# A maximum with zero moved from the third normalisation to the copies that follow it

## The chip, the cores and the metric

The kernel runs on one core of one Trainium2 chip. TensorE (PE) multiplies matrices into PSUM, VectorE (DVE) and ScalarE (ACT) do elementwise passes, GpSimd (POOL) does elementwise passes and issues indirect DMAs, and SyncE (SP) issues the plain DMAs. The metric is the device time of one execution in microseconds; before the change it is 1345.75 us, the median of three runs (1345.01 to 1346.95).

## The reference

Two graph layers, each behind a normalisation over the 128 features of a node and a maximum with zero. All is float32, for 50000 nodes and 12500 edges.

```
h = maximum(layernorm(x), 0)
u = segment_sum(h[src], dst) + segment_sum(e, dst)
out = relu(u @ W1 + b1) @ W2 + b2 + h                # first layer
x = x + layernorm(out) * gamma + beta
h = maximum(layernorm(x), 0)                         # "H1" of the kernel
m = silu(concat(h[src], e) @ mw1 + mb1)
a = segment_sum(m, dst)
x = x + h + silu(concat(h, a) @ uw1 + ub1) @ uw2 + ub2
```

## The kernel before

Work is cut into groups of 896 rows: 7 tiles of 128 rows, so an SBUF tile is 128x896. There are 56 DENSE groups (all nodes), 14 SRC groups (nodes at the source of edges) and 14 DST groups (nodes at their target), 84 in all, numbered q. Their order is written out by `plan` (L50): SRC and DENSE in turn (q 0 to 27), four DENSE, DST and DENSE in turn (q 32 to 59, DST at even q), then DENSE only (q 60 to 83).

The kernel is a software pipeline over ticks. Every engine has a function `step(t)` that it calls for s = -3 or -1 up to the last tick, and what it does for a group at tick s is given by the distance: `s - 5` is the group five ticks back. Part of the ticks are in hardware loops of four, the others straight code. The engines aren't in lockstep: each one goes through its own steps and waits on semaphores that count groups, so POOL's step 51 can run later than DVE's.

For a group q the steps are these.

- Statistics of x on DVE (step q), the factors by a chain of 12 small instructions (`chain`, L1187 to L1219) that serves three groups' normalisations at once and ends with L1218. ACT's step a waits at its head for the chain that DVE runs in its step a + 1.
- ACT, step q: h = Relu of the first normalisation (L942). DVE, step q + 2, adds a row, or for DST the first layer's sum from PSUM. ACT, step q + 2: the second normalisation (L969). Then times gamma, on DVE (L1253) or POOL (L845), and plus x and beta (POOL L842, then DVE L1275), which gives Z.
- ACT, step q + 4: H1 = Relu of the third normalisation of Z (L1021), seven activations into one of two buffers `H1[q % 2]`.
- DENSE groups: PE transposes H1 into PSUM (L1109, step q + 5), DVE copies it to `HT` (L1305, DVE's step q + 6, at the end of the step), PE multiplies it (L1141), ACT takes SiLU (L1004), PE adds up in another PSUM tile a bias, H1 itself as a product with the identity (L1096) and the second product (L1100), and DVE adds Z and gives y (L1298).
- DST groups: SP stores H1; POOL adds Z and H1 (L865, POOL's step q + 5) and SP stores the sum for the update. SRC groups: SP stores H1 for the messages.
- Ahead of a DST group ACT and PE do the first layer's hidden part in four chunks, `hidden(c)`: a product on PE (L1058), Relu on ACT (L955), and an aggregate on PE (L1071). Chunks 0 and 1 fall on the even steps of ACT and PE, chunks 2 and 3 on the odd ones.

Later stages: messages (from tick 64) gather rows of the stored H1 with POOL's indirect DMAs (L914), PE transposes them and ACT copies them (L994); updates (from tick 87) load H1 of DST groups, PE transposes it and DVE copies it (L464), and POOL scatters the new rows to the output (L560).

Of the kernel before, what the change touches and what calls it, by code (L numbers as in the profile page):

```python
# [32 lines left out]
ALU = mybir.AluOpType  # L33
ACT = mybir.ActivationFunctionType
AX_X = mybir.AxisListType.X

P = 128
G = 7
GR = G * P
# [7 lines left out]
SRC, DST, DENSE = "src", "dst", "dense"  # L47


def plan(n_edge_groups, n_dense_groups):  # L50

    first = [SRC, DENSE] * n_edge_groups
    gap = [DENSE] * 4
    second = [DST, DENSE] * n_edge_groups
    rest = [DENSE] * (n_dense_groups - 2 * n_edge_groups - 4)
    kinds = first + gap + second + rest
    lag, ahead = 8, 3
    loops = []
    start = 0
    for part in (first, gap, second, rest):  # L60
        lo, hi = start + lag + (BODY if start == 0 else 0), start + len(part) - ahead
        if part is rest:
            lo, hi = max(lo, start + 4 + 4), min(hi, start + 4 + n_edge_groups)
        if hi - lo >= 2 * BODY:
            lo += (start - lo) % BODY
            loops.append((lo, lo + (hi - lo) // BODY * BODY))
        start += len(part)
    upd = len(kinds) + 3
    lo = upd + 6
    loops.append((lo, lo + (upd + n_edge_groups - lo) // BODY * BODY))  # L70
    return kinds, loops, len(first), len(first + gap + second) + 4, upd
# [18 lines left out]
def gnn_program(nc, x, e, src_t, dst_t, prev_t, keys, after, ident, edge_no, edge_row, w1, b1, w2, b2, gamma, beta,  # L90
# [17 lines left out]
    def is_kind(q, *which):  # L108
        return 0 <= q < NQ and kinds[q] in which
# [8 lines left out]
    def number(q):  # L118
        return count(q, kinds[q]) - 1
# [18 lines left out]
    def ring(q, each=16):  # L138
        return (number(q) // 2 + 1) * each
# [31 lines left out]
    with ctx:  # L171
# [26 lines left out]
        Z = tiles("x1", 4)  # L198
        H1 = tiles("h1", 2)
        ZH = tiles("x1_h1", 2)  # L200
        Y = tiles("y", 2)
        HT = tiles("h1T", 2)
        S1 = tiles("silu", 2)
# [7 lines left out]
        HD = sb("hidden", [P, HC, GR])  # L211
# [19 lines left out]
        UB = sb("UB1", [P, 1])  # L231
        ID = sb("ident", [P, P])
# [26 lines left out]
        PS = [ctx.enter_context(nc.psum_tensor(f"ps{i}", [P, 1024], F32)) for i in range(4)]  # L259
        HALVES = ((0, 512), (512, GR))  # L260
# [10 lines left out]
        def flat(t):  # L271
            return t[:].rearrange("p t d -> p (t d)")
# [55 lines left out]
        h1_done = sem("h1_done")  # L328
        zh_done = sem("zh_done")
# [12 lines left out]
        t_done = sem("t_done")  # L342
# [111 lines left out]
        def update_vector(dve, t):  # L454
            i, n, there = update(t, 2)
            if there:
                dve.wait_ge(ut2_done, i + 1)
                if n == 0:
                    dve.wait_ge(qe_stored[0], 16 * (NG // 2))
                    dve.wait_ge(qe_stored[1], 16 * (NG // 2))  # L460
                    dve.wait_ge(agg_mm, HC * NG)
                else:
                    dve.wait_ge(um_done, i)
                dve.tensor_copy(UHT[n % 2], UPS[n % 2][1][:, 0:GR]).then_inc(uh_done, 1)  # L464
            i, n, there = update(t, 1)
            if there:
                if n >= 1:
                    dve.wait_ge(uq_done, i)
                else:
                    dve.wait_ge(eq_done, NG)  # L470
                dve.tensor_copy(KC[:], KCF[:, bass.ds(i * G, G + 1)]).then_inc(uk_done, 1)
                dve.wait_ge(up_in[n % 2], ring_of(t, 2, 1) * 48)
                if n >= 1:
                    dve.wait_ge(us_done, i)
                dve.wait_ge(uk_done, i + 1)
                equal_tiles(dve, KR[n % 2]).then_inc(uq_done, 1)
            i, n, there = update(t, 3)
            if there:
                dve.wait_ge(uy_mm, i + 1)
                dve.wait_ge(uz_in[n % 4], ring_of(t, 4, 3) * 16)  # L480
                if n >= 2:
                    dve.wait_ge(scattered[n % 2], t.at(lambda q: 16 * G * ((q - UPD0) // 2), 3))
                dve.tensor_tensor(UY[n % 2].rearrange("p t d -> p (t d)"), UPS[n % 2][1][:, 0:GR], flat(MQ[n % 4]),
                                  ALU.add).then_inc(uy_done, 1)
# [337 lines left out]
        def _(pool):  # L822
# [11 lines left out]
            def step(t):  # L834
                s = t.s
# [10 lines left out]
                if is_kind(s + 3, SRC, DST):  # L846
# [8 lines left out]
                    for u in range(G):  # L855
# [1 line left out]
                            out=X[(s + 3) % 4][:, u, :], out_offset=None, in_=x,  # L857
                            in_offset=bass.IndirectOffsetOnAxis(ap=IX[n % 2][:, u:u + 1], axis=0),
                            bounds_check=last_node, oob_is_err=False).then_inc(x_gathered[n % 2], 16)
                if is_kind(s - 5, DST):  # L860
                    n = number(s - 5)
                    pool.wait_ge(h1_done, t.at(lambda q: q + 1, 5))
                    if n >= 2:
                        pool.wait_ge(zh_stored[n % 2], t.at(lambda q: ring(q) - 16, 5))
                    pool.tensor_tensor(ZH[n % 2][:], Z[(s - 5) % 4][:], H1[(s - 5) % 2][:], ALU.add).then_inc(zh_done, 1)  # L865
                if is_kind(s, SRC):

                    n = number(s)
# [60 lines left out]
        def _(act):  # L929
            act.wait_ge(ready, 1)  # L930

            def step(t):
# [55 lines left out]
                if there:  # L988
                    act.wait_ge(mt_done, i + 1)
                    if n < 2:  # L990
                        act.wait_ge(agg_mm, HC * NG)
                    else:
                        act.wait_ge(mm_done, i - 1)
                    act.copy(HD[:, n % 2, :], PS[1][:, 0:GR]).then_inc(mh_done, 1)  # L994

                if is_kind(s + 2, DST):
                    hidden(0, -2)

                if is_kind(s - 5, DENSE):
                    n = number(s - 5)  # L1000
                    act.wait_ge(u_done, t.at(lambda q: number(q) + 1, 5))
                    if n >= 2:
                        act.wait_ge(y_mm, t.at(lambda q: number(q) - 1, 5))
                    act.activation(flat(S1[n % 2]), PS[0][:, 0:GR], ACT.Silu, bias=UB[:, 0:1], scale=1.0).then_inc(silu_done, 1)  # L1004
                if is_kind(s + 1, DST):
                    hidden(3, -1)
                if is_kind(s + 2, DST):
# [2 lines left out]
                if exists(s - 4):  # L1010
                    q = s - 4
                    act.wait_ge(z_done, t.at(lambda q: q + 1, 4))

                    if is_kind(q - 2, DST):
                        act.wait_ge(zh_done, t.at(lambda q: number(q) + 1, 6))
                    if is_kind(q - 2, DENSE):
                        act.wait_ge(y_mm, t.at(lambda q: number(q) + 1, 6))
                    if is_kind(q - 2, SRC, DST):
                        act.wait_ge(h1_stored[q % 2], t.at(lambda q: stores(q, SRC, DST), 6))
                    for u in range(G):  # L1020
                        ins = act.activation(H1[q % 2][:, u, :], Z[q % 4][:, u, :], ACT.Relu,  # L1021
                                             bias=nb[:, 2, u:u + 1], scale=rs[:, 2, u:u + 1])
                    ins.then_inc(h1_done, 1)

                i, n, there = message(t, 3)
                if there:
# [11 lines left out]
        def _(pe):  # L1038
# [9 lines left out]
            def step(t):  # L1048
# [41 lines left out]
                if is_kind(s - 6, DENSE):  # L1090
                    n = number(s - 6)
                    if n >= 1:
                        pe.wait_ge(y_done, t.at(lambda q: number(q), 6))
                    bias(pe, PS[2], 2)
                    for lo, hi in HALVES:
                        pe.matmul(PS[2][:, lo:hi], ID[:], flat(H1[(s - 6) % 2])[:, lo:hi], start=False, stop=False,  # L1096
                                  skip_group_check=True)
                    pe.wait_ge(silu_done, t.at(lambda q: number(q) + 1, 6))
                    for u in range(G):
                        ins = pe.matmul(PS[2][:, u * P:(u + 1) * P], S1[n % 2][:, u, :], U2[:],  # L1100
                                        start=False, stop=True, skip_group_check=True)
                    ins.then_inc(y_mm, 1)
# [81 lines left out]
        def _(dve):  # L1184
# [36 lines left out]
            def step(t):  # L1221
# [60 lines left out]
                if is_kind(s + 2, DST):  # L1282
# [7 lines left out]
                    ins = equal_tiles(dve, KR[n % 2])  # L1290
                    ins.then_inc(eq_done, 1)

                if is_kind(s - 7, DENSE):
                    n = number(s - 7)
                    dve.wait_ge(y_mm, t.at(lambda q: number(q) + 1, 7))
                    if n >= 2:
                        dve.wait_ge(y_stored[n % 2], t.at(lambda q: ring(q) - 16, 7))
                    dve.tensor_tensor(flat(Y[n % 2]), PS[2][:, 0:GR], flat(Z[(s - 7) % 4]), ALU.add).then_inc(y_done, 1)  # L1298

                if is_kind(s - 6, DENSE):  # L1300
                    n = number(s - 6)
                    dve.wait_ge(t_done, t.at(lambda q: number(q) + 1, 6))
                    if n >= 2:
                        dve.wait_ge(u_done, t.at(lambda q: number(q) - 1, 6))
                    dve.tensor_copy(flat(HT[n % 2]), PS[0][:, 0:GR]).then_inc(ht_done, 1)  # L1305
                update_vector(dve, t)

            def meet1():
# [47 lines left out]
```

## Time and profile before

| what | before |
|---|---|
| median of three runs | 1345.75 us |
| profiled execution | 1344.09 us |
| its span in the trace | 1342.3 us |
| busy DVE / POOL / PE / ACT | 1138.8 / 951.3 / 937.1 / 879.1 us |
| mean granted TensorE clock | 0.838 of full speed |

Busy time of an engine is the sum of what its instructions take from start to end in the trace, so it includes time in which an instruction has begun and is held up. In order of time the stages are: SRC and DENSE to about 400 us, DST and DENSE to about 860 us, DENSE and messages to about 1155 us, updates to the end.

### The profile page before, as it was taken

To read this page: it belongs to the slowest core of one execution; us is meant where nothing else is said; L and a number is where in the kernel's file an instruction comes from. 1 tells how busy PE (TensorE), PEld (TensorE's weight loads), DVE (VectorE), ACT (ScalarE), POOL (GpSimd) and SP (SyncE) were. 2 spreads that over 40 slices of the span, in tenths; PEclk is the share of its full clock that TensorE was granted. 3 is DMA by queue.
4 is the path that set the end of the run, shared out by engine and by line. 5 is a ranking of instruction groups with operands and counts; after the bars stand their busy time and mean duration, and the time that the engine had idled before them with its cause. 6 is when DMAs were issued, how large, how long until landed. Compare 5 with 4: busy or idle time off the path is not lost. (4 is left out here: it accounts for less than half of the span.)

```text
span 1342.3 us, 18205 instructions
## 1 busy us (share of the span) xinstructions
PE 937.1 (70%) x4673; PEld 637.7 (48%) x4673; DVE 1138.8 (85%) x2712; ACT 879.1 (65%) x1976; POOL 951.3 (71%) x928
## 2 busy tenths in 40 slices
PE   1236465565568999888888873377878886899990
PEld 1224333333345666555556642144555653477770
DVE  5879989989999889999999999999999999634440
ACT  1577787777668678677787686688777776521220
POOL 7888888888548877888888864578888732017775
PEclk9657768666669999899999995688888887899995
DMA  4545335333533223432332323335564421467740
GB/s 131 87 94 160 104 110 174 102 116 111 175 118 102 80 101 115 147 104 98 104 131 100 126 69 102 121 115 194 156 197 151 158 96 42 155 199 226 249 159 32
DMA packets 72489, 171.52 MB, mean 128 GB/s; under 512 B 19635, under 2 KB 26315, under 8 KB 72418
## 3 DMA queue, kind: packets, MB, share of 16 engines
q1 hardware_dynamic: 53602, 151.21, 34.9%
q0 software_dynamic: 18816, 19.51, 5.4%
q8 instruction: 27, 0.44, 0.1%
q14 instruction: 44, 0.36, 0.1%
HBM read 105.95 MB, written 71.03 MB: 132 GB/s over the span
## 5 line engine op out<-in xcount | busy, mean ns | idle before, releaser
L942 ACT ACTIVATE work<-x_in,minus_mean_rstd,rstd 128x128 f32<-128x128 f32 x588 | 235.1, 481 | 193.1 <-DVE minus_mean_rstd L1218 193.1
L856 POOL DMA_INDIRECT x_in<-in_x,gather_index x196 | 204.3, 1042 | 64.2 <-issue 63.3
L1021 ACT ACTIVATE h<-x,minus_mean_rstd,rstd 128x128 f32<-128x128 f32 x588 | 234.6, 483 | 0.0
L969 ACT ACTIVATE work<-work,minus_mean_rstd,rstd 128x128 f32<-128x128 f32 x588 | 234.4, 481 | 0.0
L1141 PE MATMUL ps<-h1T,UW 128*128 128x512 f32 x224 | 141.4, 771 | 126.5 <-DVE h1T L1305 126.5
L842 POOL TENSOR_TENSOR x_beta<-x_in,beta_row 128x896 f32<-128x896 f32 x84 | 179.0, 2133 | 8.3 <-DVE x L1275 7.2
L281 DVE BATCH_NORM_STATS2 stats<-x_in 128x6 f32<-128x256 f32 x336 | 140.9, 421 | 32.5 <-DMA x_in<-in_x,gather_index 32.5
L1109 PE MATMUL ps<-ident,h 128*128 128x128 f32 x392 | 64.8, 315 | 124.2 <-ACT h L1021 123.8
L1058 PE MATMUL ps<-uT,W 128*128 128x512 f32 x224 | 106.7, 602 | 56.8 <-ACT uT L962 29.6
L845 POOL TENSOR_TENSOR work<-work,gamma_row 128x896 f32<-128x896 f32 x35 | 75.3, 2152 | 96.7 <-ACT work L969 96.7
L1141 PEld LDWEIGHTS ps<-h1T,UW 128*128 128x128 f32 x224 | 53.6, 258 | 187.6 <-DVE h1T L1305 139.3
L281 DVE BATCH_NORM_STATS2 stats<-work 128x6 f32<-128x256 f32 x336 | 140.8, 420 | 0.0
L895 POOL DMA_INDIRECT map_value<-slot_of_node_scratch,map_index x98 | 113.5, 1158 | 29.0 <-issue 29.0
L879 POOL DMA_INDIRECT slot_of_node_scratch<-map_value,map_index x98 | 111.2, 1135 | 27.8 <-issue 27.8
L281 DVE BATCH_NORM_STATS2 stats<-x 128x6 f32<-128x256 f32 x336 | 119.3, 418 | 2.9
L1096 PE MATMUL ps<-h,ident 128*128 128x512 f32 x224 | 118.2, 657 | 0.0
L560 POOL DMA_INDIRECT out<-msg_h,gather_index x98 | 96.0, 980 | 28.2 <-issue 27.0
L1100 PEld LDWEIGHTS ps<-UW,silu 128*128 128x128 f32 x784 | 105.1, 206 | 18.9 <-issue 7.3
L1109 PEld LDWEIGHTS ps<-ident,h 128*128 128x128 f32 x392 | 52.6, 162 | 128.6 <-ACT h L1021 105.2
L1213 DVE SCALAR_TENSOR_TENSOR chain<-chain 128x21 f32<-128x21 f32 x264 | 113.0, 428 | 0.5
L1004 ACT ACTIVATE silu<-ps,UB 128x896 f32<-128x896 f32 x56 | 56.3, 1006 | 76.4 <-PE ps L1141 63.8
L1100 PE MATMUL ps<-UW,silu 128*128 128x128 f32 x784 | 103.6, 287 | 0.0
(111 smaller groups left out, 2083.0 us busy)
## 6 DMA issues: line engine op xcount, KB each, us to landing
x_in<-in_x SPq DMA_DIRECT2D x56, 448.0 KB, 3.7
out<-y SPq DMA_DIRECT2D x56, 448.0 KB, 4.2
key_row<-in_keys SPq DMA_DIRECT2D x28, 448.0 KB, 5.7
e_in<-in_e SPq DMA_DIRECT2D x14, 448.0 KB, 6.0
v_scratch<-v SPq DMA_DIRECT2D x14, 448.0 KB, 5.7
edge_part_scratch<-hidden SPq DMA_DIRECT2D x14, 448.0 KB, 6.4
h_src_scratch<-h SPq DMA_DIRECT2D x14, 448.0 KB, 6.8
v_window<-v_scratch SPq DMA_DIRECT2D x14, 448.0 KB, 4.4
```

Of the source, the lines that this page charges most:

```text
L281: return dve.bn_stats(st[:, which, 2 * j:2 * j + 2, :].rearrange("p t k -> p (t k)"), paired(rows, j))
L842: pool.tensor_tensor(XB[(s - 1) % 4][:], X[(s - 1) % 4][:], each(BT), ALU.add).then_inc(x_beta, 1)
L856: pool.indirect_dma_start(out=X[(s + 3) % 4][:, u, :], out_offset=None, in_=x, in_offset=bass.IndirectOffsetOnAxis(ap=IX[n % 2][:, u:u + 1 ...
L895: pool.indirect_dma_start(out=MV[n % 2][:, u:u + 1], out_offset=None, in_=slot_d, in_offset=bass.IndirectOffsetOnAxis(ap=MX[n % 2][:, u:u ...
L942: ins = act.activation(W[s % 4][:, u, :], X[s % 4][:, u, :], ACT.Relu, bias=nb[:, 0, u:u + 1], scale=rs[:, 0, u:u + 1])
L969: ins = act.activation(W[(s - 2) % 4][:, u, :], W[(s - 2) % 4][:, u, :], ACT.Identity, bias=nb[:, 1, u:u + 1], scale=rs[:, 1, u:u + 1])
L1021: ins = act.activation(H1[q % 2][:, u, :], Z[q % 4][:, u, :], ACT.Relu, bias=nb[:, 2, u:u + 1], scale=rs[:, 2, u:u + 1])
L1096: pe.matmul(PS[2][:, lo:hi], ID[:], flat(H1[(s - 6) % 2])[:, lo:hi], start=False, stop=False, skip_group_check=True)
L1100: ins = pe.matmul(PS[2][:, u * P:(u + 1) * P], S1[n % 2][:, u, :], U2[:], start=False, stop=True, skip_group_check=True)
L1109: ins = pe.transpose(PS[0][:, u * P:(u + 1) * P], H1[(s - 5) % 2][:, u, :], ID[:])
L1141: ins = pe.matmul(PS[0][:, lo:hi], UW[:, 0, :], flat(HT[number(s - 5) % 2])[:, lo:hi], start=True, stop=True)
L1213: ins = dve.scalar_tensor_tensor(out=b, in0=var, scalar=-0.5, in1=a, op0=ALU.mult, op1=ALU.mult)
```

## The change

H1 is stored and kept without the maximum with zero. It is taken instead wherever H1 is read: by ACT in the copy of the transposed rows to HT (which was DVE's), by ACT in the message copy, by DVE in the update's copy, and by DVE in the sum with Z for DST groups, which was POOL's and is now one scalar_tensor_tensor. The output's H1 comes from HT, transposed back on PE into the PSUM sum. On ACT, the copy stands where SiLU stood and SiLU goes to the end of the step. The loop of the DENSE-only stage begins later, which leaves too few ticks for it, so ticks 68 to 75 become straight code. In the diff the block removed with `pool.` is in POOL's step, and the block added with `scalar_tensor_tensor` is in DVE's step, behind the statistics and `equal_tiles` and ahead of y's add.

```diff
-            lo, hi = max(lo, start + 4 + 4), min(hi, start + 4 + n_edge_groups)
+            lo, hi = max(lo, start + 4 + 8), min(hi, start + 4 + n_edge_groups)
...
-                dve.tensor_copy(UHT[n % 2], UPS[n % 2][1][:, 0:GR]).then_inc(uh_done, 1)
+                dve.tensor_scalar(UHT[n % 2], UPS[n % 2][1][:, 0:GR], 0.0, None, ALU.max).then_inc(uh_done, 1)
...
-                if is_kind(s - 5, DST):
-                    n = number(s - 5)
-                    pool.wait_ge(h1_done, t.at(lambda q: q + 1, 5))
-                    if n >= 2:
-                        pool.wait_ge(zh_stored[n % 2], t.at(lambda q: ring(q) - 16, 5))
-                    pool.tensor_tensor(ZH[n % 2][:], Z[(s - 5) % 4][:], H1[(s - 5) % 2][:], ALU.add).then_inc(zh_done, 1)
...
-                    act.copy(HD[:, n % 2, :], PS[1][:, 0:GR]).then_inc(mh_done, 1)
+                    act.activation(HD[:, n % 2, :], PS[1][:, 0:GR], ACT.Relu).then_inc(mh_done, 1)
 
                 if is_kind(s + 2, DST):
                     hidden(0, -2)
+
+                if is_kind(s - 5, DENSE):
+                    n = number(s - 5)
+                    act.wait_ge(t_done, t.at(lambda q: number(q) + 1, 5))
+                    if n >= 2:
+                        act.wait_ge(y_mm, t.at(lambda q: number(q) - 1, 5))
+                    act.activation(flat(HT[n % 2]), PS[0][:, 0:GR], ACT.Relu).then_inc(ht_done, 1)
+                if is_kind(s + 1, DST):
+                    hidden(3, -1)
+                if is_kind(s + 2, DST):
+                    hidden(1, -2)
+
+                if exists(s - 4):
+                    q = s - 4
+                    act.wait_ge(z_done, t.at(lambda q: q + 1, 4))
+
+                    if is_kind(q - 2, DST):
+                        act.wait_ge(zh_done, t.at(lambda q: number(q) + 1, 6))
+                    if is_kind(q - 2, DENSE):
+                        act.wait_ge(t_done, t.at(lambda q: number(q) + 1, 6))
+                    if is_kind(q - 2, SRC, DST):
+                        act.wait_ge(h1_stored[q % 2], t.at(lambda q: stores(q, SRC, DST), 6))
+                    for u in range(G):
+                        ins = act.activation(H1[q % 2][:, u, :], Z[q % 4][:, u, :], ACT.Identity,
+                                             bias=nb[:, 2, u:u + 1], scale=rs[:, 2, u:u + 1])
+                    ins.then_inc(h1_done, 1)
...
                     act.activation(flat(S1[n % 2]), PS[0][:, 0:GR], ACT.Silu, bias=UB[:, 0:1], scale=1.0).then_inc(silu_done, 1)
...
-                    for lo, hi in HALVES:
-                        pe.matmul(PS[2][:, lo:hi], ID[:], flat(H1[(s - 6) % 2])[:, lo:hi], start=False, stop=False,
-                                  skip_group_check=True)
+                    for u in range(G):
+                        pe.matmul(PS[2][:, u * P:(u + 1) * P], HT[n % 2][:, u, :], ID[:], is_transpose=True,
+                                  start=False, stop=False, skip_group_check=True)
...
+                if is_kind(s - 5, DST):
+                    n = number(s - 5)
+                    dve.wait_ge(h1_done, t.at(lambda q: q + 1, 5))
+                    if n >= 2:
+                        dve.wait_ge(zh_stored[n % 2], t.at(lambda q: ring(q) - 16, 5))
+                    dve.scalar_tensor_tensor(out=ZH[n % 2][:], in0=H1[(s - 5) % 2][:], scalar=0.0, in1=Z[(s - 5) % 4][:],
+                                             op0=ALU.max, op1=ALU.add).then_inc(zh_done, 1)
+
...
-                if is_kind(s - 6, DENSE):
-                    n = number(s - 6)
-                    dve.wait_ge(t_done, t.at(lambda q: number(q) + 1, 6))
-                    if n >= 2:
-                        dve.wait_ge(u_done, t.at(lambda q: number(q) - 1, 6))
-                    dve.tensor_copy(flat(HT[n % 2]), PS[0][:, 0:GR]).then_inc(ht_done, 1)
```

## Rows read from the trace of the kernel before

**Rows 1.** The page, part 1: busy us (share of the span) and instructions by engine.
```profile
PE 937.1 (70%) x4673; PEld 637.7 (48%) x4673; DVE 1138.8 (85%) x2712; ACT 879.1 (65%) x1976; POOL 951.3 (71%) x928
```

**Rows 2.** Groups of instructions: line, engine, form, count | busy us, mean ns | idle before.
```profile
L856 POOL DMA_INDIRECT x_in<-in_x,gather_index x196 | 204.3, 1042 | 64.2 <-issue 63.3 <-ACT h L1021 0.9
...
L1275 DVE TENSOR_TENSOR x<-work,x_beta 128x896 f32<-128x896 f32 x84 | 90.0, 1072 | 0.0
...
L1032 ACT ACTIVATE v<-ps 128x896 f32<-128x896 f32 x14 | 12.7, 906 | 3.9 <-PE ps L1167 3.9
```

**Rows 3.** DVE in order of time: start us, us, engine line operation.
```profile
675.11 0.18 DVE L1205 TENSOR_SCALAR chain<-stats 128x21 f32<-128x21 f32 x1
675.32 6.20 DVE L1207 TENSOR_SCALAR chain<-chain 128x21 int32<-128x21 int32 x1
...
685.85 0.16 DVE L1218 SCALAR_TENSOR_TENSOR minus_mean_rstd<-stats,rstd 128x21 f32<-128x21 f32 x1
...
688.70 1.08 DVE L1305 COPY h1T<-ps 128x896 f32<-128x896 f32 x1
689.69 0.18 DVE L1205 TENSOR_SCALAR chain<-stats 128x21 f32<-128x21 f32 x1
...
691.83 2.46 DVE L1213 SCALAR_TENSOR_TENSOR chain<-chain 128x21 f32<-128x21 f32 x1
...
697.57 0.16 DVE L1218 SCALAR_TENSOR_TENSOR minus_mean_rstd<-stats,rstd 128x21 f32<-128x21 f32 x1
...
703.67 0.17 DVE L1205 TENSOR_SCALAR chain<-stats 128x21 f32<-128x21 f32 x1
```

**Rows 4.** POOL in order of time, from 675 us.
```profile
675.17 2.10 POOL L865 TENSOR_TENSOR x_h<-x,h 128x896 f32<-128x896 f32 x1
...
679.39 2.09 POOL L845 TENSOR_TENSOR work<-work,gamma_row 128x896 f32<-128x896 f32 x1
...
704.03 2.09 POOL L865 TENSOR_TENSOR x_h<-x,h 128x896 f32<-128x896 f32 x1
```

**Rows 5.** ACT in order of time, one even step; in brackets idle time before.
```profile
686.04 2.80 ACT L942 ACTIVATE work<-x_in,minus_mean_rstd,rstd 128x128 f32<-128x128 f32 x7 [4.99 <-DVE minus_mean_rstd L1218]
...
692.24 0.99 ACT L955 ACTIVATE hidden<-ps,B 128x896 f32<-128x896 f32 x1
...
696.00 2.79 ACT L1021 ACTIVATE h<-x,minus_mean_rstd,rstd 128x128 f32<-128x128 f32 x7
```

**Rows 6.** PE in order of time, from 689 us.
```profile
689.69 1.77 PE L1058 MATMUL ps<-uT,W 128*128 128x512 f32 x4 [2.27 <-ACT uT L962]
691.29 1.67 PE L1141 MATMUL ps<-h1T,UW 128*128 128x512 f32 x4
...
704.13 0.55 PE L411 MATMUL ps<-bias_parts,ones 3*128 3x512 bf16 x2
...
713.29 1.73 PE L1071 MATMUL ps<-W,hidden 128*128 128x128 f32 x14
...
718.64 3.07 PE L1058 MATMUL ps<-uT,W 128*128 128x512 f32 x4 [3.62 <-ACT uT L962]
```

**Rows 7.** DVE in order of time: chain ends of steps 37, 57, 59, and step 58's start.
```profile
481.18 0.17 DVE L1218 SCALAR_TENSOR_TENSOR minus_mean_rstd<-stats,rstd 128x21 f32<-128x21 f32 x1
...
772.43 0.16 DVE L1218 SCALAR_TENSOR_TENSOR minus_mean_rstd<-stats,rstd 128x21 f32<-128x21 f32 x1
...
776.28 0.17 DVE L1205 TENSOR_SCALAR chain<-stats 128x21 f32<-128x21 f32 x1
...
797.13 0.16 DVE L1218 SCALAR_TENSOR_TENSOR minus_mean_rstd<-stats,rstd 128x21 f32<-128x21 f32 x1
```

**Rows 8.** ACT in order of time: H1 of group 54.
```profile
803.83 2.79 ACT L1021 ACTIVATE h<-x,minus_mean_rstd,rstd 128x128 f32<-128x128 f32 x7
```

**Rows 9.** By stretch: start:end, us, busy PE, PEld, DVE, ACT, POOL (count), clock, DMA, GB/s.
```profile
333.00:412.00 79.00, 46.00 (x156) 29.32 (x156) 76.87 (x186) 57.63 (x137) 43.21 (x38) 0.68 0.42 139
...
1075.00:1155.00 80.00, 59.23 (x253) 35.59 (x253) 76.11 (x171) 57.13 (x133) 22.73 (x11) 0.85 0.24 87
```

More of the change, by code:

```diff
@@ L1000, in step @@
                     n = number(s - 5)
-                    act.wait_ge(u_done, t.at(lambda q: number(q) + 1, 5))
+                    act.wait_ge(t_done, t.at(lambda q: number(q) + 1, 5))
                     if n >= 2:
                         act.wait_ge(y_mm, t.at(lambda q: number(q) - 1, 5))
-                    act.activation(flat(S1[n % 2]), PS[0][:, 0:GR], ACT.Silu, bias=UB[:, 0:1], scale=1.0).then_inc(silu_done, 1)
+                    act.activation(flat(HT[n % 2]), PS[0][:, 0:GR], ACT.Relu).then_inc(ht_done, 1)
                 if is_kind(s + 1, DST):
@@ L1016, in step @@
                     if is_kind(q - 2, DENSE):
-                        act.wait_ge(y_mm, t.at(lambda q: number(q) + 1, 6))
+                        act.wait_ge(t_done, t.at(lambda q: number(q) + 1, 6))
                     if is_kind(q - 2, SRC, DST):
@@ L1020, in step @@
                     for u in range(G):
-                        ins = act.activation(H1[q % 2][:, u, :], Z[q % 4][:, u, :], ACT.Relu,
+                        ins = act.activation(H1[q % 2][:, u, :], Z[q % 4][:, u, :], ACT.Identity,
                                              bias=nb[:, 2, u:u + 1], scale=rs[:, 2, u:u + 1])
                     ins.then_inc(h1_done, 1)
+                if is_kind(s - 5, DENSE):
+                    n = number(s - 5)
+                    act.wait_ge(u_done, t.at(lambda q: number(q) + 1, 5))
+                    if n >= 2:
+                        act.wait_ge(y_mm, t.at(lambda q: number(q) - 1, 5))
+                    act.activation(flat(S1[n % 2]), PS[0][:, 0:GR], ACT.Silu, bias=UB[:, 0:1], scale=1.0).then_inc(silu_done, 1)
                 i, n, there = message(t, 3)
```

## The prediction

> **What bounds the kernel now.** The page first: VectorE (DVE) is busy for 1138.8 of 1342.3 us, GpSimd (POOL) for 951.3, the others less [rows 1]. The figure for DVE misleads, and the second view, DVE in order of time over one pair of ticks of the stage that runs DST and DENSE groups in turn, says why. I number ticks as DVE's code does: step 51 begins at 675.11, step 52 at 689.69, step 53 at 703.67. In step 51 an instruction on 128x21 numbers "takes" 6.20 us from 675.32, where others of its kind take 0.18 [rows 3]. Beside it POOL runs three passes of 2.1 us: the add of L865, x_beta and the product with gamma (the first and the last stand there) [rows 4]. So a small DVE instruction is held until POOL's passes end: 6.0 us of step 51, and 2.3 us of step 52 (the row at 691.83). POOL's rows name no wait; DVE is working or held. The pair takes 28.6 us (675.11 to 703.67) for both.
>
> The third view is ScalarE (ACT) in order of time [rows 5]. The question for this change is when H1 of a DST group is ready, because DVE will now wait for it. ACT's step begins when DVE has finished the chain of small instructions that gives the factors: L1218 runs 685.85 to 686.01, and ACT's first pass starts at 686.04 [rows 3, 5]. By the program's counts (ACT's step a needs CHAIN * (a + 1), which DVE reaches in its step a + 1) this is ACT's step 50, in which it makes H1 of group 46, and DVE's step 51 is where the add for s - 5 = 46 is put. H1 of group 46 runs 696.00 to 698.79; DVE's step 51 is over at 689.69. POOL could afford this: it is behind DVE, and takes group 46 only at 704.03 (the add at 675.17 was for group 44) [rows 4].
>
> **The wait that the change adds.** The new DVE instruction stands behind the statistics of step 51 (and of each odd step from 37 to 63, 14 times) and waits for h1_done of s - 5. The copy of L1305 (688.70) leaves that place, so DVE arrives at about 688.7 and H1 is 10.1 us away. Behind the waiting instruction stands DVE's whole next step, with the chain that ACT, then PE and POOL wait for. This is a loop: chain, ACT's passes up to H1, the add, two steps of DVE up to the next such chain. Its length at the pair above:
> - Chain end to H1 end is 698.79 - 686.01 = 12.8 us now. ACT's order changes inside it. SiLU (L1004) leaves its place between hidden 0 (692.24) and hidden 1, and the copy of the transposed rows with Relu comes there. ACT has not done this one; the nearest row, L1032, a pass over 128x896 of PSUM with no bias, has 906 ns [rows 2]. PE then does L1141 (1.67 us) after that copy instead of at 691.29 beside hidden 0, and hidden 1's product (1.77, as the row at 689.69) stands behind it in PE's order [rows 6]. So: hidden 0 ends 693.2, copy 694.1, L1141 695.7, hidden 1's product 697.4, hidden 1 on ACT 698.4, H1 (2.8 long, 0.1 overlapped) 701.1. That is 15.1 us.
> - The add: a scalar_tensor_tensor of 128x896 is in no row; L1275, two such operands from SBUF, has 1072 ns, 1.0 to the next start [rows 2]. No 896-wide pass of DVE in these rows is shorter, so that is also the lower end; the upper is that with a hold of 2.1 us by a POOL pass. I take 1.1 with the semaphore.
> - Step 52, start to next start: 14.0 us, with its hold of 2.3 [rows 3].
> - Step 53 up to its chain's end, as 675.11 to 686.01: 10.9 less the 6.0 held is 4.9. Of POOL's three passes L865's is gone; x_beta's can run while DVE waits, since POOL is no longer late; gamma's waits for ACT's L969 of the odd step, which comes some 30 us after the chain, where DVE's next odd step begins. So 4.9 + 2.1 = 7.0.
>
> Sum: 15.1 + 1.1 + 14.0 + 7.0 = 37.2 us. A second loop goes through PE: from hidden 0's product to H1's end 10.8 (copy and L1141 included), the add 1.1, DVE's even chain 8.0 (689.69 to 697.73), ACT's first pass and hidden 2 3.7, hidden 3's product 1.7, then bias, aggregates, neighbour sums and transposes 9.2 (704.13 to 713.29) and the last aggregate 1.6: 36.1 [rows 3, 6]. PE would idle some 10 us in it, and after 3.62 us of idle the product of 718.64 took 3.07 us where that of 689.69 took 1.77; with what follows I count 1.7 for the lower clock. That gives 37.8. I take 37.5.
>
> **The sum.** From the chain of step 37 (481.18) to that of step 57 (772.43) there are ten pairs in 291.3 us [rows 7]; new 375, so +84. After step 57's chain the next step begins 16.2 us later instead of 3.7 (776.28): +12.5. Steps 59, 61 and 63 have no hidden layer beside them; there H1 ends 9.3 us after the chain (797.29 to 806.62) and stays so, SiLU being replaced by the copy: 10.4 instead of 3.7, three times +6.7 = +20 [rows 7, 8]. L865's pass no longer holds DVE in these three: -6. Where DVE is the bound and gets no new wait (76.87 of 79 us busy from 333 on, 76.11 of 80 from 1075 on, and three steps from 862), the 1.08 us copy goes [rows 3, 9]: 14 steps, -15; ACT gets 0.9 for each, and I take -12.
> The profiled execution took 1344.1 us (1.8 over its span): 1344.1 + 84 + 12.5 + 20 - 6 - 12 = 1442.6. The runs' median, 1345.75, is 1.7 above it: 1444.
>
> **What I cost at nothing.** In the first stage (SRC and DENSE) POOL issues gathers and scatters with no wait but its own issue (63.3 us of the 64.2 ahead of L856) [rows 2], and what DVE saves there is idle time; so it is while POOL gathers for the messages. If POOL were not the bound there, each DENSE group would give back 1.08 us, some 25 us in all; this is no part of the sum, and of the low end below. The transposes in the place of L1096's products stand ahead of SiLU's product on PE, while ACT makes H1. Relu for Identity or for copy is the same pass. The update's maximum is one pass of 896 PSUM numbers like the copy. Eight ticks as straight code instead of a loop: straight code runs in the same stage before and behind them, zero.
>
> **A rule weighed.** The row shows the hold: 6.20 us for a tiny instruction while POOL passes run [rows 3, 4]. The Trainium skill, SBUF — State Buffer, section "Who interferes with whom", says that a vector instruction with two SBUF inputs contends with a GpSimd instruction that reads SBUF, and that the later one is blocked for the whole of the other. By that rule the new add is a candidate itself. Rival 3 prices it from rows.
>
> **Rivals.**
> 1. POOL's passes all fall into DVE's wait. For it: POOL gets 9 us of slack a pair. Against: gamma's pass hangs on ACT. DVE's loop is then 32.8 and PE's at full clock 36.1 - 2.3 = 33.8: 3.7 less in ten pairs, 1407.
> 2. PE's clock stays low through the aggregates too after the long idle, say 2.5 us more a pair and 28 in all: 1472.
> 3. Each new add is held by an x_beta pass: 2.1 x 14 = 29, 1473. For it: every POOL pass of this stage holds something. Against: L1275 reads two SBUF tiles as well and its 84 passes have a mean of 1072 ns, so none was held [rows 2]; and x_beta should be over before H1 is.
> 4. The other side: H1 is in time. Then DVE swaps a pass of 1.08 for an equal one, L865's pass and its hold go from each pair, and the loop of PE and ACT binds. That loop is 10.8 for hidden 0's product to H1's end, SiLU 0.9, first pass and hidden 2 3.7, hidden 3 1.7, 9.2 and 1.6: 27.9. So 28.6 to 27.9 in fourteen pairs and the -12: 1323. It decides if H1's end lies before that of the statistics; it lies 10.1 us behind.
> 5. The wait is met by an earlier group's count, and the gains of 4 are lost again: within 0.2%.
>
> **Chances.** Forecast 0.57, rival 1 0.15, rival 2 0.12, rival 3 0.09, rival 4 0.03, rival 5 0.02, something slower but milder 0.02. The range, 1408 to 1474, takes in rivals 1 to 3 at the near side of each. Slower by over 0.2% (about what a measurement of this kernel can tell from no change) 0.95, within it 0.02, faster 0.03.
>
> **What would show it.** In the changed kernel: DVE idle ahead of the new add, ended by ACT's H1, 14 times, most of them 10 us or more; odd chains 37 to 38 us apart from step 37 to 57; H1's end 15 us behind the chain's; no small DVE instruction in an odd step over 4 us; DVE's busy time lower while the span grows; PE's clock falling once a pair. I am wrong if that wait is under 3 us each time, or if the pairs stay below 33 us.

## The result, and the profile after

The changed kernel takes 1473.3 us (median of four runs, 1472.45 to 1475.37) against 1345.5 us for the kernel before in the same comparison: a ratio of 1.095 [1.0931, 1.0969]. Its profiled execution has a span of 1471.8 us. The prediction said 1444, 1408 to 1474, and slower: the way is right, the time is 29 us above the forecast and 0.7 us inside the range.

The page of the changed kernel, parts 1 and 5 (line, engine, form, count | busy us, mean ns | idle before and what ended it):

```profile
PE 928.6 (63%) x4841; PEld 662.3 (45%) x4841; DVE 1037.9 (71%) x2670; ACT 927.8 (63%) x2032; POOL 916.0 (62%) x914
...
L845 POOL TENSOR_TENSOR work<-work,gamma_row 128x896 f32<-128x896 f32 x35 | 77.5, 2215 | 289.9 <-ACT work L963 289.9
...
L1299 DVE SCALAR_TENSOR_TENSOR x_h<-h,x 128x896 f32<-128x896 f32 x14 | 26.9, 1924 | 185.6 <-ACT h L1015 185.6
```

PE, DVE and POOL are busy for less time, only ACT for more, and the span has grown by 129.5 us [rows 1]. The last row is the new sum of Z and H1 for DST groups: DVE stands idle for 185.6 us ahead of its 14 instances, and ACT's H1 ends all of it. The next wait of DVE by size is that of y's add for PE, 69.2 us.

DVE in order of time over one pair, its steps 53 and 54 (the pair of [rows 3] two groups on):

```profile
789.75 0.17 DVE L1206 TENSOR_SCALAR chain<-stats 128x21 f32<-128x21 f32 x1
...
796.20 0.17 DVE L1219 SCALAR_TENSOR_TENSOR minus_mean_rstd<-stats,rstd 128x21 f32<-128x21 f32 x1
...
814.53 2.99 DVE L1299 SCALAR_TENSOR_TENSOR x_h<-h,x 128x896 f32<-128x896 f32 x1 [15.38 <-ACT h L1015]
817.45 0.17 DVE L1206 TENSOR_SCALAR chain<-stats 128x21 f32<-128x21 f32 x1
...
829.02 0.17 DVE L1206 TENSOR_SCALAR chain<-stats 128x21 f32<-128x21 f32 x1
```

ACT in the same stretch:

```profile
796.49 2.80 ACT L936 ACTIVATE work<-x_in,minus_mean_rstd,rstd 128x128 f32<-128x128 f32 x7 [1.74 <-DVE minus_mean_rstd L1219]
801.62 0.91 ACT L956 COPY uT<-ps 128x896 f32<-128x896 f32 x1 [2.33 <-PE ps L404]
...
805.46 1.01 ACT L949 ACTIVATE hidden<-ps,B 128x896 f32<-128x896 f32 x1 [0.23 <-PE ps L1059]
806.36 0.91 ACT L998 ACTIVATE h1T<-ps 128x896 f32<-128x896 f32 x1
810.72 1.01 ACT L949 ACTIVATE hidden<-ps,B 128x896 f32<-128x896 f32 x1 [3.44 <-PE ps L1059]
811.62 2.79 ACT L1015 ACTIVATE h<-x,minus_mean_rstd,rstd 128x128 f32<-128x128 f32 x7
```

DVE's chain ends at 796.37 and lets ACT's step begin at 796.49. H1, the passes of L1015, ends at 814.41, and DVE, which had finished its statistics before 799.2, starts the sum at 814.53. Then its whole next step stands between it and the chain that ACT needs again. The pair takes 39.3 us (789.75 to 829.02) instead of 28.6 [rows 3].

The table gives the time between starts of DVE's steps, worked out from the row `chain<-stats` that opens each one. Where two kernels have the same code in a stage, their profiled executions differ there by up to 5 us (287.4 and 292.4, 275.6 and 280.0 for steps 37 to 57 in the experiments below), so a smaller difference in one stage says nothing by itself.

| DVE's steps | 1-24 | 24-37 | 37-57 | 57-64 | 64-80 | 80 to the end |
|---|---|---|---|---|---|---|
| before | 271.0 | 179.5 | 286.5 | 90.7 | 209.0 | 280.9 |
| after | 271.7 | 180.7 | 391.7 | 110.3 | 218.3 | 274.7 |

The difference is 105 us in the ten pairs with a hidden layer, 20 us in the seven steps behind them, 9 us where messages are made, and -6 us in the tail.

### The profile page after: what moved, and what is told of

Same layout as the page of the kernel before. It is cut to its first block and busy times, and to the rows that moved or that the text cites. A ratio compares the mean times of both kernels' runs of the same rounds, so it can differ in the third digit from the quotient of the medians.

```text
span 1471.8 us, 18193 instructions
## 1 busy us (share of the span) xinstructions
PE 928.6 (63%) x4841; PEld 662.3 (45%) x4841; DVE 1037.9 (71%) x2670; ACT 927.8 (63%) x2032; POOL 916.0 (62%) x914
## 5 line engine op out<-in xcount | busy, mean ns | idle before, releaser
L1142 PE MATMUL ps<-h1T,UW 128*128 128x512 f32 x224 | 148.8, 806 | 212.1 <-ACT h1T L998 212.1
L1015 ACT ACTIVATE h<-x,minus_mean_rstd,rstd 128x128 f32<-128x128 f32 x588 | 234.6, 483 | 0.0
L1059 PE MATMUL ps<-uT,W 128*128 128x512 f32 x224 | 115.2, 644 | 125.5 <-ACT hidden L949 119.3
L1299 DVE SCALAR_TENSOR_TENSOR x_h<-h,x 128x896 f32<-128x896 f32 x14 | 26.9, 1924 | 185.6 <-ACT h L1015 185.6
L1059 PEld LDWEIGHTS ps<-uT,W 128*128 128x128 f32 x224 | 45.2, 219 | 174.8 <-ACT hidden L949 130.8
L889 POOL DMA_INDIRECT map_value<-slot_of_node_scratch,map_index x98 | 104.3, 1065 | 28.8 <-issue 28.8
L1101 PE MATMUL ps<-UW,silu 128*128 128x128 f32 x784 | 116.7, 310 | 7.9 <-ACT silu L1024 7.7
L1101 PEld LDWEIGHTS ps<-UW,silu 128*128 128x128 f32 x784 | 110.7, 224 | 12.6 <-ACT silu L1024 12.6
L1307 DVE TENSOR_TENSOR y<-ps,x 128x896 f32<-128x896 f32 x56 | 60.7, 1084 | 69.4 <-PE ps L1101 69.2
L1072 PE MATMUL ps<-W,hidden 128*128 128x128 f32 x784 | 106.7, 301 | 0.0
```

The costliest lines, as they stand in the source:

```text
L1059: ins = pe.matmul(PS[1][:, lo:hi], W1[:, c * P:(c + 1) * P], UT[:, lo:hi], start=True, stop=True)
L1072: ins = pe.matmul(PS[3][:, u * P:(u + 1) * P], HD[:, c, u * P:(u + 1) * P], W2[:, c, :], start=False, stop=(c == HC - 1), skip_group_check ...
L1142: ins = pe.matmul(PS[0][:, lo:hi], UW[:, 0, :], flat(HT[number(s - 5) % 2])[:, lo:hi], start=True, stop=True)
```

## The experiments

Each kernel was timed beside the kernel before; ratios are to that kernel.

**The sum one step later.** The changed kernel, but for

```diff
-                if is_kind(s - 5, DST):
-                    n = number(s - 5)
-                    dve.wait_ge(h1_done, t.at(lambda q: q + 1, 5))
+                if is_kind(s - 6, DST):
+                    n = number(s - 6)
+                    dve.wait_ge(h1_done, t.at(lambda q: q + 1, 6))
```

and the same shift in the rest of the block. The DST stage's hardware loop begins four ticks later with it, as the expectation says.

> The changed kernel, with one edit: DVE does the sum of Z and H1 for a DST group one step later (s - 6 instead of s - 5, in the even step), when H1 has been made. The loop of the DST stage begins one body later, since the wait for the store begins only with the third group. Theory A (the 10 us wait of DVE for H1 is the loss of the DST stage, 105 us between steps 37 and 57 and 20 more up to step 64): pairs fall from 39.2 to 27.5 to 29 us and the time to 1340 to 1360, with the 9 us that the message stage got slower still in it. Rival R (ACT's new order, the copy before hidden 1 and SiLU last, stretches the loop of ACT and PE to 36 us or more by itself, and DVE's wait is only where that shows): the wait is gone and the pairs stay over 34 us, 1410 or more.

Measured: 1351.0 us, ratio 1.0042 [1.0029, 1.0055]. DVE's steps 37 to 57 take 287.4 us. DVE in order of time in this kernel, one pair:

```profile
652.18 0.17 DVE L1206 TENSOR_SCALAR chain<-stats 128x21 f32<-128x21 f32 x1
...
663.54 0.19 DVE L1206 TENSOR_SCALAR chain<-stats 128x21 f32<-128x21 f32 x1
...
676.50 1.08 DVE L1299 SCALAR_TENSOR_TENSOR x_h<-h,x 128x896 f32<-128x896 f32 x1
679.79 0.17 DVE L1206 TENSOR_SCALAR chain<-stats 128x21 f32<-128x21 f32 x1
```

The sum has no wait ahead of it, and the pair is 27.6 us (28.7 in the mean). The place of one instruction is worth 122 us of the change's 128: theory A holds, and R, which had 1410 or more, falls. What is left of the change costs 6 us in all. The loop's later start goes with this edit, and with those of the other kernels that have the sum in step s - 6; no run tests it by itself (the last experiment tests such a later start in the DENSE stage alone).

**The sum on POOL again.** The changed kernel with POOL's block back at its old place. This kernel leaves the maximum with zero out of the sum (it is a plain add, as the expectation says), so it shows the time and not the same result.

> The changed kernel, with the sum of Z and H1 for DST groups back on POOL at its old place, as a plain add (the maximum with zero is left out of this sum alone). Everything else of the change stays. Theory A: DVE's wait is gone, pairs of 28 to 29.5 us, bound by POOL and the loop of ACT and PE, 1345 to 1362. Rival R: 1410 or more. Beside the run with the add one step later it prices POOL's pass: 0 to 25 us.

Measured: 1365.7 us, ratio 1.0152 [1.013, 1.0174]; steps 37 to 57 take 300.8 us, 30.1 a pair. The wait is gone here too; the time lies 4 us above the 1362 that A had as the top. Beside the run before it, the sum on POOL costs 15 us more.

**The sum on DVE without the rest of the change.** The kernel before, POOL's block removed, the block of the first experiment added to DVE's step ahead of y's add.

> The kernel before, with the sum of Z and H1 on DVE as in the changed kernel but in step s - 6, where it has nothing to wait for (the DST stage's loop begins one body later). POOL is rid of its pass and of its hold on DVE. Theory A: DVE per pair 20.0 + 1.1 work, 6.3 held, 0.3 idle: 27.8 instead of 28.7, so 1330 to 1338. Rival (the pass of POOL was no bound, and its hold moves elsewhere): 1343 to 1356, as DVE has 1.1 us more to do.

Measured: 1331.9 us, ratio 0.9903 [0.9878, 0.9929]. Steps 37 to 57 take 275.6 us, 27.6 a pair. The group of the sum in this kernel:

```profile
L1292 DVE SCALAR_TENSOR_TENSOR x_h<-h,x 128x896 f32<-128x896 f32 x14 | 15.1, 1076 | 0.0
```

It is as long as the tensor_tensor of [rows 2], no instance is held, and it waits for nothing. So taking POOL's pass out, and with it its hold on DVE, is worth 13 us where the sum waits for nothing. The rest of the change, ACT's copy and its order, then costs 19 us (1351.0 against 1331.9, timed together): 12 us in steps 37 to 57 (287.4 against 275.6) and 13 us in steps 64 to 80, less 6 us in the tail. So ACT's new order is not free in the DST stage, though at 1.2 us a pair it is far from the 5 and more that rival R needed.

**The wait without the rest of the change.** The kernel before, POOL's block removed, and

```diff
                     dve.tensor_copy(flat(HT[n % 2]), PS[0][:, 0:GR]).then_inc(ht_done, 1)
+                if is_kind(s - 5, DST):
+                    n = number(s - 5)
+                    dve.wait_ge(h1_done, t.at(lambda q: q + 1, 5))
...
```

> The kernel before, with the sum of Z and H1 for DST groups moved from POOL to DVE's step s - 5, here behind the copy of HT: ahead of it the engines would wait in a ring (DVE for H1, ACT for SiLU ahead of H1, PE for HT, DVE behind its wait). ACT and PE keep their order. Theory A (DVE's wait for H1 is the loss): H1 ends 12.8 to 13.9 us after the chain, add 1.1 to 3, even step 11.6 to 14, next chain 6.6: pairs of 33.5 to 36.5 instead of 28.7, 1415 to 1445. Rival R (the wait only shows where ACT's new order costs): within 10 us of 1345.

Measured: 1452.1 us, ratio 1.0827 [1.0809, 1.0846]. The group of the sum in this kernel:

```profile
L1305 DVE SCALAR_TENSOR_TENSOR x_h<-h,x 128x896 f32<-128x896 f32 x14 | 16.3, 1165 | 115.9 <-ACT h L1015 115.9
```

This kernel is 110 us slower than the kernel before although POOL's pass is gone. Beside the kernel with the sum in step s - 6 (1331.9) the wait costs 120 us, about what it costs in the changed kernel (122). DVE's idle time is shorter, 8.3 us each time instead of 13.3, for two reasons: H1 comes 13.9 to 17.1 us behind the chain instead of 15.7 to 23.8, and DVE does y's add and the copy of HT before it waits. The pair is 37.6 us all the same, over the 36.5 that I had as the top: in each of the two kernels I had H1 earlier than it came.

In the place that the sum has in the changed kernel, ahead of y's add and the copy of HT, this kernel cannot run to its end, by the ring of waits that the expectation names. That place is possible only with the other part of the change, in which ACT makes HT and takes H1 ahead of SiLU.

**PE kept at work, 35 products.** The changed kernel, with

```diff
                     ins.then_inc(y_mm, 1)
+                    if is_kind(s + 1, DST) and number(s + 1) >= 1:
+                        pe.wait_ge(g_done, t.at(lambda q: q - 1, -1))
+                        for k in range(35):
+                            pe.matmul(PS[3][:, k % G * P:(k % G + 1) * P], ID[:], ID[:], start=True, stop=True, skip_group_check=True)
```

> The changed kernel, with 35 products of 128x128 added on PE in each DST pair's odd step, after y's products, into the PSUM tile that the aggregates overwrite: some 7 us of work in PE's 10 us of idle time, so that its granted clock need not fall. Theory D (of the 39.3 us of a pair, 2 to 3 come from hidden 3's product and the aggregates at the lower clock): pairs fall to 36.5 to 38 and the time to 1450 to 1465. Rival E (the pair is DVE's loop, with the hold by x_beta's pass in it, and PE has slack): within 4 us of 1473.

Measured: 1493.4 us, ratio 1.1126 [1.1108, 1.1145]. Both theories missed. The products (two rows of the trace each) began 4 us after y's, since they wait for DVE's g_done, and ended 4 us after hidden 2 was ready; what hidden 3 and the aggregates saved at the higher clock went there, and the pair stayed at 39.3. The first pair grew from 43.9 to 50.2 us. This run could not tell D from E.

**15 products.** The same with `range(15)`.

> The changed kernel with 15 instead of 35 added products in PE's idle time of each DST pair. With 35 (1493) they ran from 759.65 to 769.98 while hidden 2 was ready at about 766, so they held hidden 3 back by 4 us, and the pair stayed at 39.3 although hidden 3 and the aggregates took 6.7 instead of 9.9 us. Theory D (the loop through PE is the longer one and its low clock costs 3 us of it): 15 products end before 766, and pairs fall from 39.3 to 36 to 38, 1445 to 1468. Rival E (the loop of DVE alone is as long, with x_beta's pass holding the add): pairs stay at 39 or more, 1470 to 1490.

Measured: 1461.0 us, ratio 1.0867 [1.0838, 1.0895], 12 us less than the changed kernel although PE does more. PE in order of time, first in the changed kernel, then in this one, from where hidden 3's product starts:

```profile
815.36 1.83 PE L1101 MATMUL ps<-UW,silu 128*128 128x128 f32 x14 [0.41 <-ACT silu L1024]
827.02 3.35 PE L1059 MATMUL ps<-uT,W 128*128 128x512 f32 x4 [9.84 <-ACT hidden L949]
830.31 0.92 PE L411 MATMUL ps<-bias_parts,ones 3*128 3x512 bf16 x2
831.16 7.34 PE L1072 MATMUL ps<-W,hidden 128*128 128x128 f32 x42
```

```profile
744.28 1.77 PE L1059 MATMUL ps<-uT,W 128*128 128x512 f32 x4 [0.33 <-ACT hidden L949]
745.99 0.55 PE L411 MATMUL ps<-bias_parts,ones 3*128 3x512 bf16 x2
746.46 4.96 PE L1072 MATMUL ps<-W,hidden 128*128 128x128 f32 x42
```

After 9.84 us of idle the same products take 11.5 us (827.02 to 838.50) instead of 7.1 (744.28 to 751.42). The granted clock over the first stretch is 0.60 of full speed, and 0.50 (1.2 GHz) up to 831.16; over the second it is 1.00 (2.4 GHz). The mean over 660 to 860 us is 0.81 in the changed kernel and 0.88 here. How this reaches H1 is seen on ACT, in this kernel behind the second stretch:

```profile
753.03 2.81 ACT L936 ACTIVATE work<-x_in,minus_mean_rstd,rstd 128x128 f32<-128x128 f32 x7 [2.52 <-DVE minus_mean_rstd L1223]
755.74 0.89 ACT L956 COPY uT<-ps 128x896 f32<-128x896 f32 x1
```

In the changed kernel ACT stood idle for 2.33 us ahead of the copy to uT, waiting for PE's neighbour sums (the row at 801.62 above); here ACT goes through its passes without that wait. From step 39 on the chain's end to H1's end is 15.1 to 15.3 us in eight of ten steps, and seven of nine pairs take 36.9 to 37.3; the ten pairs take 381.3 us instead of 391.7. Theory D holds: the low clock was on the loop. The pairs then stand at about the 37.2 us that the prediction had for DVE's own loop.

**Message products first.** The kernel of the first experiment, with PE's block of the messages ahead of the product with HT:

```diff
+                i, n, there = message(t, 3)
+                if there:
...
                 if is_kind(s - 5, DENSE):
                     pe.wait_ge(ht_done, t.at(lambda q: number(q) + 1, 5))
...
-                i, n, there = message(t, 3)
-                if there:
...
```

> The changed kernel with the sum on DVE one step later (1351), and in the message stage PE does the products of the messages ahead of the product with HT. Theory B (the message stage costs 12 us more than before since the messages' SiLU on ACT waits for PE's message products, which now stand behind a product that waits for ACT's copy): ticks 70 to 80 back to 134 to 138 us from 148.5, so 1337 to 1342. Rival C (y comes late because SiLU is last in ACT's step): still 146 or more, 1348 to 1353.

Measured: 1330.1 us, ratio 0.9922 [0.9904, 0.9941]. Steps 70 to 80 take 131.6 us instead of 148.5. The time is 21 us less than 1351, or 16 us by the two ratios, since the kernel before was 3 us faster in this comparison. What goes away is seen in the changed kernel, PE and then ACT in order of time in the message stage:

```profile
1141.08 3.35 PE L1142 MATMUL ps<-h1T,UW 128*128 128x512 f32 x4 [3.50 <-ACT h1T L998]
1144.22 2.95 PE L1164 MATMUL ps<-x_h,ident 128*128 128x512 f32 x4
1147.01 1.73 PE L1168 MATMUL ps<-MW,hidden 128*128 128x128 f32 x14
```

```profile
1140.13 0.90 ACT L998 ACTIVATE h1T<-ps 128x896 f32<-128x896 f32 x1
...
1148.77 0.92 ACT L1033 ACTIVATE v<-ps 128x896 f32<-128x896 f32 x1 [3.30 <-PE ps L1168]
1149.59 1.64 ACT L936 ACTIVATE work<-x_in,minus_mean_rstd,rstd 128x128 f32<-128x128 f32 x4
```

The messages' products need nothing from HT but stand behind it on PE, and HT's copy now stands behind ACT's first passes; ACT's step ends with the messages' SiLU, which waits 3.30 us for them, and the next step cannot begin. Part of that wait is again PE's clock: HT's product takes 3.35 us behind 3.50 us of idle, at a granted clock of 0.50 (1.2 GHz), where the same product takes 1.67 us in [rows 6]. Theory B holds. The time is below its 1337 as steps 70 to 80 fell below the 134 that it had, and steps 80 to 87 are faster too (79.5 instead of 84.9 us).

**The copy on ACT in the tail.** The kernel before with the sum on DVE in step s - 6, and for the last eight DENSE groups HT's copy on ACT and SiLU behind H1 (`s - 5 >= NQ - 8`).

> The kernel before with the sum on DVE in step s - 6 (1332), and for the last eight DENSE groups the copy of HT on ACT and SiLU behind H1, as in the changed kernel. Theory F (the tail of the DENSE stage is bound by DVE, and the 1.08 us copy goes from each of its ticks): 5 to 7 us less than 1332. Rival: ACT's longer step takes it back, 1330 to 1334.

Measured: 1325.0 us, ratio 0.9882 [0.9866, 0.9899]. Steps 80 to the end take 273.4 us instead of 281.4 without that edit. The run without it, in another comparison, gave 0.9903 [0.9878, 0.9929], and the two intervals overlap; by the times the gain is likely and not certain, by the stage it is 8 us.

**Both in the late stages.** The same for the groups from 62 on, with the message products first and the later loop start.

> The kernel before with the sum on DVE in step s - 6, the copy of HT on ACT and SiLU behind H1 for the DENSE groups from 62 on (so in the message stage and the tail alone), and PE's message products ahead of the product with HT. The DST stage keeps DVE's copy. If the stages add up as measured one by one (DST stage 276 us from the run with 1332, ticks 64 to 87 and the rest 474 from the run with 1330), it takes 1312 to 1319. If the message stage stays bound by POOL's gathers whatever the others do, 1322 to 1326.

Measured: 1319.8 us, ratio 0.9806 [0.9773, 0.984], the fastest of all: 1.9% faster than the kernel before. It lies a little above the 1312 to 1319 that adding up gave and below the 1322 to 1326 of the other expectation. Of its four runs two (1316.0 and 1316.6) lie in the first range and two (1323.0 and 1323.1) in the second, so it does not decide between them. The profiled one is of the longer pair: steps 37 to 57 took 280.0 us in it (276 was the term), steps 64 to the end 479.2 (474).

**Straight code for ticks 68 to 75 alone.**

> The kernel before with the first line of the diff alone: ticks 68 to 75 as straight code instead of a loop. Both theories: nothing, within 0.2% of the kernel before.

Measured: 1343.1 us, ratio 0.9994 [0.9976, 1.0011]: no difference.

## Why the prediction held, and which of its terms were off

The mechanism is the one forecast: DVE waits for an H1 that its own chain, in the same step, lets ACT begin. It was read from three rows, the end of L1218, the start of ACT's step and the end of L1021 10 us behind DVE's arrival [rows 3, 5]. The first and the fourth experiments show it from both sides: without the wait 1351, with the wait alone 1452. The number is less well earned. The forecast was 29 us short, and the range held the result by 0.7 us. Its top was set by rivals 2 and 3, at 1472 and 1473, and neither came at its price; 9 us or more came from the message stage, for which the range had nothing. That it lies inside is in part luck.

- **Ten pairs, +84.** It was 100.5 (the odd chains end at 483.20 and 874.95, 391.8 us instead of 291.3). The term was too small in two places. The first pair took 44.0 us: H1 of group 32 comes 23.8 us behind the chain; before, too, that distance was longer there, 18.5 us against 12.8 to 15.4 in the steps that follow, and I had set it equal to them. (ACT waits there twice for PE, 3.18 us each time, for the neighbour sums and for hidden 0's product, with y's products still ahead of the latter.) That is 6.5 us. The other nine took 38.6 us in the mean and not 37.5: 10 us. Of the loop's parts the even step and the odd chain came close to what was worked out where the sum was not held (14.0 + 7.0; 14.0 + 6.6 in steps 44 and 45). The chain to H1 was 15.1 by my count and 15.7 to 18.8 by the trace, and 15.1 to 15.3 in most steps once PE's clock was kept up. So the part mis-sized is PE's lower clock through hidden 3's product and the aggregates: I had 1.7 us for it, it is 4.4 at the pair shown. That is the mechanism of rival 2, but not its price: the nine pairs took 1.1 us over the 37.5 and not 2.5.
- **The sum's own 1.1 us.** In seven of 14 instances it was held, and lasted up to 4.58 us. POOL in order of time in the changed kernel, at the pair shown:

```profile
814.33 0.20 POOL L915 COPY slot_of_src<-map_value 128x7 int32 x1
814.49 2.08 POOL L842 TENSOR_TENSOR x_beta<-x_in,beta_row 128x896 f32<-128x896 f32 x1
829.74 2.08 POOL L845 TENSOR_TENSOR work<-work,gamma_row 128x896 f32<-128x896 f32 x1 [13.18 <-ACT work L963]
```

x_beta began 0.04 us ahead of the sum, which lasted 2.99 us: 1.09 and the hold. The last row is gamma's pass, at the start of DVE's next odd step, where the prediction had it. The hold by x_beta is that of rival 3. The Trainium skill says in SBUF — State Buffer, section "Who interferes with whom", that a vector instruction with two SBUF inputs contends with a GpSimd instruction that reads SBUF, and that the one that issues second is blocked. The trace agrees: the sum ended at 817.52, 0.95 us after x_beta's end. But rival 3's price, +29 us, did not come: where the sum is held, as here, the step behind it (54) has no hold and takes 11.6 us instead of 14.0. In the DST stage the pass of x_beta is paid for in one place or the other.
- **Behind step 57, +12.5, +20 and -6.** This was 13.6 for step 57, and 10.4 for the six steps behind it where I had 14.
- **Messages, 0.** They cost 13 us in steps 70 to 80 (148.7 instead of 135.7 us; the kernel with the wait alone has 135.5). I took POOL's gathers for the bound and everything beside them for hidden. ACT's step grew past them by a wait that I did not look for: the messages' SiLU behind PE's products behind HT's copy. This is the step of the prediction that failed. It was in "what I cost at nothing", where the new order of ACT deserved the walk that it got in the DST stage.
- **The copy off DVE, -12.** Only the tail with the drain shows it, with 6 us, here and in the kernel with the sum one step later. Steps 24 to 37 came out at +1 us where I had about -3.5, which is within what equal code differs by. Steps 64 to 70 are 4 us shorter, but not by the copy: with the sum one step later, where the copy is off DVE as well, they take 73.4 us, and before 73.3.
- **The signs.** DVE's busy time fell by 101 us while the span grew, no instruction of the chain in steps 37 to 63 is over 3 us long, and PE's clock falls once a pair, as the prediction said they would. The wait is longer than the 10 us given, 13.3 in the mean.

What stays open: why steps 37 to 57 took 292 us with the message products first and 287 without, which touches nothing in that stage.

## What to carry to other kernels

When an operation moves to another engine, it moves to that engine's place in the pipeline too: a consumer on an engine that lags can cost nothing and the same consumer on the engine that leads can close a loop, here for 122 us; look which instruction of the leading engine releases the producer, and put the consumer behind the next one. Then walk each stage in which the receiving engine's order changed, not only the stage with the new wait. An engine that waits longer may also come back slower: PE's idle time had a price of its own, of which a few products that nobody needs bought back 12 us here; too many of them cost 20.

## What the runs showed of the hardware

TensorE's granted clock can set the pace although the engine is idle for a third of the time (busy 132 of 200 us): hidden 3's product and the aggregates took 11.5 us at 0.60 of full speed after 9.84 us of idle, and 7.1 us at full speed after 15 useless products. A small DVE instruction was held by POOL passes for their full length, 6.20 us for three in a row [rows 3, 4]; a 128x896 one lasted up to 4.58 us instead of 1.09, beside two passes. Where no elementwise pass of POOL's ran beside it, the scalar_tensor_tensor of 128x896 took 1076 ns, the same as the tensor_tensor (1072). POOL's indirect DMA instructions ran beside nine of those 14 and did not lengthen them.
